# Graph network with two layer norms: a last stage that normalizes two steps together, and a table of sums that starts at the divisor's small term

### What is the reference?

```python
x = _layernorm(x + two_graph_convolutions(x, src, dst, edge_attr))   # (50000, 96)
# attention over edges (rows = src, cols = dst), 4 heads of 24
exp_s = exp(clip(einsum("ehd,ehd->eh", q, k), -10.0, 10.0))
norms = segment_sum(exp_s, rows)[rows]
w = exp_s / (norms + 1e-08)
res = segment_sum(w[:, :, None] * v, rows).reshape(N, 96)
x = _layernorm(x + (x + res))          # (a - mean) / sqrt(var + 1e-5), per row
```

### What does the change do?

The table of sums starts with 1e-8 in its four divisor columns, so that the last stage takes the reciprocal straight from the loaded sums. The steps are shifted: step 0 holds half the rows and all 24 others are whole. Variance, root, scale and shift are found once for step 0 and once for each pair of steps (1, 2), (3, 4), ... over 32 rows. `last_pre` has four buffers. VectorE makes `last_pre` of step g between the variance and the scale of the pair before it. ScalarE takes the next pair's root in the middle of the rows of an even step. Stores are issued two iterations later in SyncE's program.

```diff
+        no_sums = zeros[:, 2 * D:2 * D + 400]
-        last_pre = carve(2, ALONG, D)
+        last_pre = carve(4, ALONG, D)
-        last_moments = carve(2, ALONG, 6)
+        last_moments = carve(2, 2 * ALONG, 6)
...
+        def last_rows(g):
+            return ALONG if g > 0 else ALONG // 2
+        def last_of(q):
+            return slice(0, 2 * ALONG) if q > 0 else slice(ALONG, ALONG + last_rows(0))
# SyncE
-                            zeros[:, None, 0:400].to_broadcast([P, 2, 400])).then_inc(sums_zeroed, 16)
+                            no_sums[:, None, :].to_broadcast([P, 2, 400])).then_inc(sums_zeroed, 16)
-                units = min(4, UNITS - 4 * s)
+                first, many = (4 * s - 2, 2) if s > 0 else (0, 1)
-            for g in range(LAST + 3 + 1):
+            for g in range(LAST + 5 + 1):
...
-                b = g - 3
+                b = g - 5
...
-                        sp.dma_start(unit_rows(out, UNITS - 2), last_out[:, b % 2, 0:TG, :]).then_inc(f_stored[b % 2], 16)
+                        for r, n in ((0, UNITS - 4), (2, UNITS - 3), (1, UNITS - 2)):
+                            sp.dma_start(unit_rows(out, n), rows[:, r * TG:(r + 1) * TG, :]).then_inc(f_stored[b % 2], 16)
# GpSimd
+            pool.wait_ge(zeros_made, 1)
+            nc.gpsimd.memset(no_sums.rearrange("p (r c) -> p r c", c=DV)[:, :, D:DV], NORM_EPS).then_inc(zeros_made, 1)
# ScalarE
+            def last_std_of(q):
+                of = last_of(q)
+                wait(act, f_var_made, q + 1)
+                nc.scalar.activation(last_std[:, q % 2, of], last_var[:, q % 2, of], ACT.Sqrt,
+                                     bias=eps[:, 0:1]).then_inc(f_std_made, 1)
+            last_std_of(0)
             for g in range(LAST + 1):
-                wait(act, f_var_made, g + 1)
-                nc.scalar.activation(last_std[:, u, :], last_var[:, u, :], ACT.Sqrt, ...
-                wait(act, f_shift_made, g + 1)
+                q, at = (g + 1) // 2, (g + 1) % 2 * ALONG
+                wait(act, f_shift_made, q + 1)
                 wait(act, *turn(f_stored, g - 2, 32))
-                for r in range(ALONG):
+                for r in range(last_rows(g)):
+                    if r == last_rows(g) // 2 and g % 2 == 0 and g < LAST:
+                        last_std_of(q + 1)
...
# VectorE
             for g in range(LAST + 2):
+                q, pair_done = (b + 1) // 2, b >= 0 and b % 2 == 0
                 if g <= LAST:
                     wait(dve, *turn(f_in, g, 32))
-                    wait(dve, f_inv_made, g)
-                    nc.vector.tensor_scalar(den[:], last_sums[:, u, :, D:DV], NORM_EPS, None, ALU.add).then_inc(f_den_made, 1)
-                    dve.wait_ge(f_den_made, g + 1)
                     wait(dve, f_res_made, g - 1)
-                    nc.vector.reciprocal(inv_den[:, u], den[:]...).then_inc(f_inv_made, 1)
+                    nc.vector.reciprocal(inv_den[:, u, 0:n * HEADS]..., last_sums[:, u, 0:n, D:DV]).then_inc(f_inv_made, 1)
                 if b >= 0:
                     dve.wait_ge(f_pre_made, b + 1)
-                    measure(last_pre[:, v], last_moments[:, v], 0, ALONG).then_inc(f_measured, 1)
-                    variance(b, ...)
-                    wait(dve, f_std_made, b + 1)
-                    nc.vector.reciprocal(last_rstd[:, v, :], last_std[:, v, :]).then_inc(f_rstd_made, 1)
-                    nc.vector.scalar_tensor_tensor(last_shift[:, v, :], ...).then_inc(f_shift_made, 1)
+                    measured = measure(last_pre[:, b % 4], last_moments[:, v], (b + 1) % 2 * ALONG, last_rows(b))
+                if pair_done:
+                    measured.then_inc(f_measured, 1)
+                    variance(q, ...)                       # over both steps' rows
                 if g <= LAST:
                     wait(dve, f_res_made, g + 1)
-                    wait(dve, f_out_made, g - 1)
+                    wait(dve, f_out_made, g - 3)
...                                                        # last_pre of step g, as before
+                if pair_done:
+                    wait(dve, f_std_made, q + 1)
+                    wait(dve, f_out_made, 2 * q - 3)
+                    nc.vector.reciprocal(last_rstd[:, v, of], last_std[:, v, of]).then_inc(f_rstd_made, 1)
+                    dve.wait_ge(f_rstd_made, q + 1)
+                    nc.vector.scalar_tensor_tensor(last_shift[:, v, of], ...).then_inc(f_shift_made, 1)
```

More of the change, by code:

```diff
@@ L59, in gnn_program @@
     LAST = UNITS * TG // ALONG
+    PAIRS = LAST // 2 + 1
+    assert LAST % 2 == 0 and UNITS == 4 * LAST + 2
     TAIL = (N - (UNITS - 1) * GE) // TG
@@ L190, in gnn_program @@
         last_sums = carve(2, ALONG, DV)
-        last_pre = carve(2, ALONG, D)
+        last_pre = carve(4, ALONG, D)
         last_out = carve(2, ALONG, D)
-        den = carve(ALONG, HEADS)
         inv_den = carve(2, ALONG * HEADS)
-        last_moments = carve(2, ALONG, 6)
[L196 to L202, removed]
+        last_moments = carve(2, 2 * ALONG, 6)
+        last_apart = carve(2 * ALONG)
+        last_squares = carve(2 * ALONG)
+        last_mean2 = carve(2, 2 * ALONG)
+        last_var = carve(2, 2 * ALONG)
+        last_std = carve(2, 2 * ALONG)
+        last_rstd = carve(2, 2 * ALONG)
+        last_shift = carve(2, 2 * ALONG)
+        def last_rows(g):
+            return ALONG if g > 0 else ALONG // 2
+        def last_of(q):
+            return slice(0, 2 * ALONG) if q > 0 else slice(ALONG, ALONG + last_rows(0))
         def group_x(g):
@@ L325, in gnn_program @@
         f_stored = ring("f_stored")
-        f_den_made = sem("f_den_made")
         f_inv_made = sem("f_inv_made")
@@ L377, in _ @@
             sp.dma_start(setup_prev[0:CH, 0:2 * P], prev_chunks).then_inc(lines_loaded, 16)
-            sp.wait_ge(zeros_made, 1)
+            sp.wait_ge(zeros_made, 2)
             for table in (m1_table, m2_table):
@@ L459, in last_views @@
             def last_views(table, s, width):
-                units = min(4, UNITS - 4 * s)
-                v = table[4 * s * GE:(4 * s + units) * GE, :].rearrange("(v w p r) d -> w p v r d", w=2, p=P, r=TG)
-                return [(v[w], units // 2) for w in range(2)]
-            for g in range(LAST + 3 + 1):
+                first, many = (4 * s - 2, 2) if s > 0 else (0, 1)
+                v = table[first * GE:(first + 2 * many) * GE, :].rearrange("(v w p r) d -> w p v r d", w=2, p=P, r=TG)
@@ L466, in _ @@
+                return [(v[w], many) for w in range(2)]
+            for g in range(LAST + 5 + 1):
                 if g <= LAST:
                     wait(sp, f_pre_made, g - 1)
-                    for w, (v, count) in enumerate(last_views(sum_table, g, DV)):
-                        sp.dma_start(last_sums[:, g % 2, w * 8:w * 8 + count * TG, :].rearrange("p (v r) d -> p v r d", r=TG),
+                    for w, (v, many) in enumerate(last_views(sum_table, g, DV)):
+                        sp.dma_start(last_sums[:, g % 2, w * many * TG:(w + 1) * many * TG, :].rearrange("p (v r) d -> p v r d", r=TG),
@@ L470, in _ @@
                                      v).then_inc(f_in[g % 2], 16)
-                b = g - 3
+                b = g - 5
                 if b >= 0:
                     wait(sp, f_out_made, b + 1)
+                    rows = last_out[:, b % 2]
                     if b < LAST:
-                        for w, (v, count) in enumerate(last_views(out, b, D)):
-                            sp.dma_start(v, last_out[:, b % 2, w * 8:w * 8 + 8, :].rearrange("p (v r) d -> p v r d", r=TG)
+                        for w, (v, many) in enumerate(last_views(out, b, D)):
+                            sp.dma_start(v, rows[:, w * many * TG:(w + 1) * many * TG, :].rearrange("p (v r) d -> p v r d", r=TG)
@@ L477, in _ @@
                                          ).then_inc(f_stored[b % 2], 16)
                     else:
-                        sp.dma_start(unit_rows(out, UNITS - 2), last_out[:, b % 2, 0:TG, :]).then_inc(f_stored[b % 2], 16)
+                        for r, n in ((0, UNITS - 4), (2, UNITS - 3), (1, UNITS - 2)):
+                            sp.dma_start(unit_rows(out, n), rows[:, r * TG:(r + 1) * TG, :]).then_inc(f_stored[b % 2], 16)
                         sp.dma_start(out[(UNITS - 1) * GE:N, :].rearrange("(p r) d -> p r d", r=TG),
-                                     last_out[0:TAIL, b % 2, 8:8 + TG, :]).then_inc(f_stored[b % 2], 16)
@@ L482, in _ @@
-            wait_all(sp, f_stored, 32, LAST + 1)
+                                     rows[0:TAIL, 3 * TG:4 * TG, :]).then_inc(f_stored[b % 2], 16)
+            wait(sp, f_stored[0], 32 * (LAST // 2) + 64)
+            wait(sp, f_stored[1], 32 * (LAST // 2))
         @block.gpsimd
@@ L566, in _ @@
                 wait(pool, f_inv_made, g + 1)
-                by_head = last_sums[:, g % 2, :, 0:D].rearrange("p r (h d) -> p r h d", d=DH)
+                n = last_rows(g)
```

(65 more changed lines are left out.)

### What does the profiler show before the change?

The page is one execution under the profiler, slowest core; times in us unless marked ns, Lnnn a source line. Parts: engine busy times, 40 slices in busy tenths (PEclk is TensorE's granted clock), DMA queues, the critical chain, the costliest instruction groups (busy, mean ns, idle before and its releaser), DMA issues.

```text
span 1914.6 us, 26721 instructions
## 1 busy us (share of the span) xinstructions
PE 1308.9 (68%) x7942; PEld 1001.5 (52%) x7942; DVE 1266.2 (66%) x4635; ACT 863.4 (45%) x1849; POOL 1346.4 (70%) x1215
## 2 busy tenths in 40 slices
PE   5777775665555545589899998989898899960000
PEld 3454443443334434477777777777777777750000
DVE  6888773434434434577786777687777867746997
ACT  1222121222111212266565666566565656645998
POOL 7777757777777777677787777777777777834442
PEclk9878787778777777799999999999999999965555
DMA  8999968987777876565666666565666656525775
GB/s 247 301 292 286 294 167 214 214 189 178 189 185 169 191 183 155 152 161 134 151 142 144 141 144 154 130 161 128 161 138 146 152 133 144 141 34 177 238 238 172
DMA packets 323252, 338.49 MB, mean 177 GB/s; under 512 B 159819, under 2 KB 279205, under 8 KB 323109
## 3 DMA queue, kind: packets, MB, share of 16 engines
q1 hardware_dynamic: 257253, 249.61, 43.6%
q0 software_dynamic: 65856, 87.18, 25.9%
HBM read 209.30 MB, written 146.56 MB: 186 GB/s over the span
## 4 chain that ended last, share of the span: by engine, by line
DVE 34%; PE 17%; issue 4%; ACT 2%; POOL 1%; DMA 1%; DVEq 0%; SPq 0%; ACTq 0%; POOLq 0%
DVE arena L822 8%; PE bank L1121 8%; DVE arena L936 4%; PE bank L1067 3%; DVE arena L850 3%; PE bank L1070 2%; PE bank L1081 2%; PE bank L1077 2%; DVE arena L896 2%; DVE arena L920 2%; DVE arena L923 1%; DVE arena L845 1%; DVE kept_x L853 1%; DVE arena L853 1%; DVE kept_c L865 1%
## 5 line engine op out<-in xcount | busy, mean ns | idle before, releaser
L487 POOL DMA_INDIRECT arena<-m_table,ptr x392 | 396.3, 1011 | 133.0 <-issue 120.2
L560 POOL DMA_INDIRECT sum_table<-arena,put_sum x196 | 310.2, 1583 | 102.9 <-issue 56.3
L487 POOL DMA_INDIRECT arena<-node_table,dst_t x196 | 188.6, 962 | 84.0 <-issue 48.8
L532 POOL DMA_INDIRECT node_table<-arena x196 | 192.5, 982 | 69.7 <-issue 55.2
L487 POOL DMA_INDIRECT kept_x<-x,arena x196 | 186.3, 951 | 59.6 <-issue 59.6
L789 DVE TENSOR_TENSOR arena<-bank,arena 96x512 f32<-96x512 f32 x49 | 33.6, 686 | 292.3 <-ACT arena L597 288.0
L616 ACT ACTIVATE arena<-bank 96x512 f32<-96x512 f32 (+1 forms) x294 | 153.3, 538 | 145.2 <-PE bank L1070 79.3
L1030 PE MATMUL bank<-ident,arena 128*96 128x128 f32 x392 | 77.9, 363 | 198.7 <-DMA arena<-m_table,ptr 198.7
L845 DVE TENSOR_TENSOR arena<-bank,arena 96x512 f32<-96x512 f32 x147 | 99.5, 677 | 166.4 <-ACT arena L616 166.4
L597 ACT ACTIVATE arena<-bank 96x512 f32<-96x512 f32 x49 | 29.1, 594 | 392.7 <-PE bank L1030 392.7
L1081 PEld LDWEIGHTS bank<-w2r,arena 97*128 97x128 f32 x1176 | 150.7, 191 | 94.1 <-DVE arena L845 67.6
(11 more groups left out here) (140 smaller groups left out, 3123.4 us busy)
## 6 DMA issues: line engine op xcount, KB each, us to landing
arena<-node_table SPq DMA_DIRECT2D x98, 576.0 KB, 4.6
node_table<-arena SPq DMA_DIRECT2D x49, 768.0 KB
sum_table<-arena SPq DMA_DIRECT2D x51, 400.0 KB, 6.8
arena<-sum_table SPq DMA_DIRECT2D x48, 400.0 KB, 3.8
arena<-x_columns SPq DMA_DIRECT2D x98, 192.0 KB, 3.6
node_table<-x SPq DMA_DIRECT2D x48, 384.0 KB, 5.9
out<-arena SPq DMA_DIRECT2D x48, 384.0 KB, 2.9
arena<-src_line SPq DMA_DIRECT2D x98, 128.0 KB, 3.8
```

Source lines behind the costliest of these rows:

```text
L487: return pool.indirect_dma_start(out=into, out_offset=None, in_=table, in_offset=bass.IndirectOffsetOnAxis(ap=idx, axis=0)).then_inc(done, 16)
L532: pool.indirect_dma_start(out=node_table, in_=m12[:, b % 3, j, :], in_offset=None, out_offset=bass.IndirectOffsetOnAxis(ap=put_agg[:, t:t ...
L560: pool.indirect_dma_start(out=sum_table, in_=sums[:, b % 2, j, :], in_offset=None, out_offset=bass.IndirectOffsetOnAxis(ap=put_sum[:, t:t ...
```

### How long did it take before?

| | |
|---|---|
| median of 3 runs | 1918.6 us (1916.02 to 1919.34) |
| the profiled execution's own time | 1916.37 us |
| its span in the trace | 1914.6 us |
| last stage, 1728 to 1900 us: VectorE busy | 151.24 of 172.00 us |
| the same: ScalarE busy | 142.15 us |
| the same: GpSimd busy | 69.67 us |
| the same: mean busy share of the DMA engines, rate | 0.65, 219 GB/s |

### What did the forecast say?

The prediction took VectorE's program order, with ScalarE close behind, to bound the last stage. About 19 us gained in 24 steps, less some 3 us given back, left 16 us: 1903 us, range 1898 to 1910 us.

### Faster or slower?

New time over old: 0.9899, so faster.

| | before | after |
|---|---|---|
| median | 1918.97 us (4 runs, 1916.02 to 1919.69) | 1899.72 us (4 runs, 1893.47 to 1903.57) |
| ratio | | 0.9899, 95% interval 0.9867 to 0.9932 |
| span of the profiled execution | 1914.6 us | 1891.7 us |
| first load of sums issued | 1728.3 us | 1723.6 us |
| last stage: from there to the span's end | 186.3 us | 168.1 us |

The kernel is 1.0% faster. The change acts in the last stage, which is 18.2 us shorter in the traces. The other 4.7 us by which the two spans differ lie in earlier stages. Each stage length is still that of one trace.

A forecast was written before the change was run, and what follows sets the result against it.

The forecast's parts named there:

- Two steps share what lies between the statistics and the next residual sum, and a pair comes to 11.9 us.: VectorE, last stage: without the addition and with shared small operations, a pair takes about 11.9 us in place of 13.6.
- 19 were forecast: Last stage: both engines come to about 6.0 us a step, 0.8 less, or 19 us in 24 steps.
- one term of 1.7 us a pair: VectorE, last stage: time from variance to next `last_pre`, with the root's wait, about 1.7 us, shared by two steps.
- ScalarE needs twice 5.83 and a root of 0.3.: ScalarE, last stage: a pair takes two times 16 rows at 5.83 us plus a 0.3 us root, about 11.9 us.
- Given back are some 3 us: Last stage's start and end: waiting for the first pair's variance and four final stores instead of two cost some 3 us.
- The rival, that ScalarE runs dry at each pair (1939 us).: Last stage: ScalarE waits 3.4 us each pair, a pair takes 15.3 us, time about 1939 us; chance of slower 0.05.
- The earlier stages don't change.: Stages before the last: claimed to stay as they were, adding nothing to the 16 us gain.

### Why was the prediction right, and which of its terms were not?

The forecast was 1903 us, 16 us less than before, and the measured time is 1899.72 us; the range, 1898 to 1910 us, held it. In part that was luck: two of the four executions took 1893.47 and 1896.85 us, and two terms were off in opposite directions, as told below.

**The main cause.** In the kernel before, VectorE's program order set the pace of the last stage: in each step it did everything from the reciprocals to the scale, with a 0.37 us wait for ScalarE's root, before the next residual sum, and a step took 6.79 us. After the change VectorE waits for the root only in the last pair, and ScalarE's rows follow each other without a gap, busy 127.51 of 128.00 us. The 24 whole steps went from 162.7 to 140.7 us and the stage from 186.3 to 168.1 us. Three runs divide those 18.2 us.

- The addition's removal alone, in the old order, took the stage to 180.8 us: 5.5 us. VectorE's order and ScalarE's round from one root over scale and rows to the next then took the same 6.57 us.
- The new order with each step's variance and root still by itself (scale behind the next residual sum, root among ScalarE's rows, four buffers, the half step first, and stores one iteration earlier than the change has them) took it to 169.1 us: 11.7 us more. Of these 10.4 us lie in the 24 whole steps (157.5 to 147.1 us), whose steady length fell from 6.57 to 6.09 us. How they divide among the parts of the new order was not run apart.
- Sharing variance, root and scale between two steps gave the last 1.0 us: 6.4 us in the whole steps, less 5.4 us at the start. Each stage is that of one trace, and by whole times these last two kernels are not told apart (0.9891 to 0.9956 of the kernel before against 0.9867 to 0.9932), so the 1.0 us is not clear of noise.

**"Two steps share what lies between the statistics and the next residual sum, and a pair comes to 11.9 us."** The direction was right and the sum came out near: VectorE's pair measured 11.52 us (a residual sum took 1.74 us and not 1.85, the variance 0.94 and not 1.1) and ScalarE's 11.67, so the 24 whole steps gave 22.0 us where 19 were forecast. But the prediction put the root's wait and the sharing into one term of 1.7 us a pair, and the runs take them apart: of the 0.95 us that a steady step lost, the addition was 0.22 us, the new order without sharing 0.48 and sharing 0.25. With each step alone in the new order VectorE still set the pace, at 6.09 us without a wait, where ScalarE would need about 5.95 us (an estimate from 16 rows of 0.36 us and a root's 0.21). Sharing took VectorE to 5.76 us a step, under ScalarE's 5.84, so ScalarE sets the pace of the changed kernel; and the longer start gave most of that gain back.

**"ScalarE needs twice 5.83 and a root of 0.3."** This term was mis-sized. The 5.83 us run to the last row's end, and the next row starts before that: 32 rows took 11.56 us, 0.36 us from start to start, though one row shows 0.45 us. A root costs 0.21 us of ScalarE's time in the chain, not 0.3. The Trainium skill's page "ScalarE: Activation LUTs", under "What ACT_TABLE_LOAD costs", gives 186 ns and 0.833 ns per element, 93 ns more for each pointer operand, and an overlap of 93 ns between neighbours; for 96 elements with a pointer scale and a pointer bias an estimate by it is 452 ns for one and 359 ns from start to start, and the trace agrees (462 ns mean of one in the changed kernel, 452 before, and 0.36 us from start to start).

**"Given back are some 3 us."** Measured 3.8: the first row comes 2.9 us earlier, but the half step takes 11.5 us before the next step's rows begin, because ScalarE waits 7.75 us for the first pair's variance; before, 5.8 us of a last step's rows stood in that place. The end behind the last row grew from 2.8 to 3.8 us, with four stores in place of two. 22.0 less 3.8 are the 18.2 us.

**The rival, that ScalarE runs dry at each pair (1939 us).** It did not happen as the change was made: in a steady pair of the trace, VectorE's shift for the next pair was ready at 1793.24 us, and ScalarE came to that pair's rows at about 1794.6 us (an estimate: eight rows of 0.36 us behind the root). It was not far off, though: with each step's root by itself and the stores as the change places them, the kernel took 1943.1 us, because the store of a step stood in SyncE's program behind a load that waited for a later residual sum, and that sum waited for a root among rows that waited for the store of two steps before. With the stores one iteration earlier the same kernel took 1904.93 us. That 1943.1 is near the rival's 1939 is chance (and the rival's sum leaves out the 3 us given back): the prediction saw a stall in the hand-over of the variance and did not look at the order of stores and loads.

**"The earlier stages don't change."** Nothing was seen to the contrary, but they scatter: the last stage began between 1723.6 and 1733.1 us in seven traces. That scatter is wider than the 3.3 us between the forecast and the median.

### What carries over to other kernels?

When a small dependent result comes back from another engine within every step, first move the wait behind the next independent piece of work and give the rows between them more buffers; batching the small operations then pays only until another engine sets the pace, less the longer fill of the first batch: here 6.4 us less 5.4. Price an engine's stream by start-to-start spacing, not by the length of one group of instructions. When roots, loads and stores move in program order, follow each store round the ring: what its place in the issuing engine's program waits for, and whether that waits for an earlier store.

### What did the runs show of the hardware?

In the run of 1943.1 us a step's two stores, issued 0.9 us behind two loads on the same queue, had landed 6 us later, and the median of one store there was 5.2 us; in the kernel before, which issued its stores midway between loads, it was 2.9 us. The page "DMA: Bandwidth & Descriptors" of the Trainium skill, under "Queues, rings and completion order", says that on each DMA engine descriptors are consumed in ring order, which agrees with a store that waits for the load ahead of it.

A VectorE operation with two inputs in SBUF stood still while GpSimd's multiplication ran. In the kernel after, the first subtraction of the first step's variance has 8 elements a partition and took 1.63 us:

```profile
1730.21 2.79 POOL L584 TENSOR_TENSOR arena<-arena 128x1536 f32<-128x1536 f32 x1 [1.64 <-DVE arena L974]
1731.39 1.63 DVE L851 TENSOR_TENSOR arena<-arena 128x8 f32<-128x8 f32 x1
1732.95 0.16 DVE L852 TENSOR_TENSOR arena<-arena 128x8 f32<-128x8 f32 x1
```

It ended at 1733.02 us, as GpSimd did at 1733.00; the next one of the same form took 0.16 us. The statistics, which read one input, ran through. The Trainium skill's page "SBUF — State Buffer", under "Who interferes with whom", says that a VectorE instruction with two SBUF inputs contends with a GpSimd instruction that reads SBUF; this trace agrees. In a steady step it costs little, since the statistics end only about 0.4 us before GpSimd does (1796.21 and 1796.57 us in one of the trace after).

Twice the width cost VectorE's small operations little: the scale's final product took 192 ns for 32 elements and 175 ns for 16, the reciprocal 346 and 253 ns.
